# Dense sources for the first eight loads of a decoder layer, and a later place for the bias rows on GpSimd

### Which function is being tuned?

```python
qkv = (x @ w_qkv).reshape(b, t, 3, 16, 64); gate = sigmoid(x @ w_gate)
q, k = elu(q) + 1, elu(k) + 1
out = causal_linear_attention(q, k, v) * gate          # numerator / (denominator + 1e-6)
x = layernorm(x + out.reshape(b, t, 1024) @ w_out)
x = layernorm(x + softmax_attention(x @ W_q + b_q, ctx @ W_k + b_k, ctx @ W_v + b_v) @ W_o + b_o)   # 16 heads of 16
x = layernorm(x + real(ifft(fft(x) @ w_freq)) + bias)
```

### What does the change do?

The host lays out the sources of the first eight loads (`XT0`, `XT1`, `VG00`, `VG01`, `CTX0`, `CTX1`, `KEY`, `VALUE`, 256 KB each) so that each load reads one unbroken block. Before, each of its 128 partitions read 2 KB out of every 4 KB. The destinations and the order of the loads stay. On GpSimd, the clearing of the bias rows, their two loads and the row of ones move behind the maxima of groups 2 and 3.

```diff
-            CTX0: (tb_hi[:, 0], tb_lo[:, 0], raw_ctx[:, 0:512], ctx_turned[:, 0]),
-            KEY: (wx_hi[:, WK], wx_lo[:, WK], k_tiles(raw[:, 0:512]), w_kv[:, 0]),
+            CTX0: (tb_hi[:, 0], tb_lo[:, 0], raw_ctx[:, 0:512], ctx_turned[0]),
+            KEY: (wx_hi[:, WK], wx_lo[:, WK], k_tiles(raw[:, 0:512]), w_kv[0]),
...
-            XT0: (ta_hi[:, 0], ta_lo[:, 0], raw[:, 4096:4608], x_turned[:, 0]),
+            XT0: (ta_hi[:, 0], ta_lo[:, 0], raw[:, 4096:4608], x_turned[0]),
...
-            VG00: (wvg_hi[:, 0, 0], wvg_lo[:, 0, 0], raw[:, 1024:1536], w_vg[0][:, 0]),
+            VG00: (wvg_hi[:, 0, 0], wvg_lo[:, 0, 0], raw[:, 1024:1536], w_vg_first[0]),
...
-            VG1: (wvg_hi[:, :, 1], wvg_lo[:, :, 1], k_tiles(keys_area[:, 0:1024]), w_vg[1]),
+            VG1: (wvg_hi[:, :, 1], wvg_lo[:, :, 1], k_tiles(keys_area[:, 0:1024]), w_vg[0]),
...
+            for grp in range(2, 4):
+                part_maxima(grp)
             after(pool.memset(bias_whole, 0.0))
             for row in (0, LOW_ROW):
                 pool.dma_start(bias_whole[row:row + 1, :], f_bias.unsqueeze(0)).then_inc(bias_landed, 16)
             after(pool.memset(ones_whole, 1.0))
             pool.tensor_copy(ones_parts, ones_whole)
-            for grp in range(2, 5):
-                part_maxima(grp)
+            part_maxima(4)
             pool.wait_ge(bias_landed, 32)
...
-        "w_kv": np.stack([by_partition(by_number(L0_xattn_W_k)), by_partition(L0_xattn_W_v)], 1),
+        "w_kv": np.stack([by_partition(by_number(L0_xattn_W_k)), by_partition(L0_xattn_W_v)]),
+        "w_vg_first": np.concatenate([w[:, :, 0:four] for w in (w_v, w_gate)], 2).transpose(1, 0, 2),
...
+    def rows(a):
+        return np.ascontiguousarray(a.reshape(-1, P, a.shape[-1]))
+    maps = [{"x": np.ascontiguousarray(by_partition(xs[c])), "x_turned": rows(xs[c].T),
+             "ctx_turned": rows(contexts[c].T), **shared} for c in range(n_cores)]
```

More of the change, by code:

```diff
@@ L16, with decoder_kernel @@
 ALL_TERMS = 16 * len(TERMS)
-def decoder_kernel(nc, x, x_turned, ctx_turned, w_kv, w_vg, w_qk, w_out, w_qo, qk_bias, b_v, b_o, w_spec_in, f_bias,
+def decoder_kernel(nc, x, x_turned, ctx_turned, w_kv, w_vg_first, w_vg, w_qk, w_out, w_qo, qk_bias, b_v, b_o, w_spec_in, f_bias,
                    consts, dft, out):
@@ L180, in decoder_kernel @@
         pieces = {
-            CTX0: (tb_hi[:, 0], tb_lo[:, 0], raw_ctx[:, 0:512], ctx_turned[:, 0]),
-            KEY: (wx_hi[:, WK], wx_lo[:, WK], k_tiles(raw[:, 0:512]), w_kv[:, 0]),
-            CTX1: (tb_hi[:, 1], tb_lo[:, 1], raw_ctx[:, 512:1024], ctx_turned[:, 1]),
-            VALUE: (wx_hi[:, WV], wx_lo[:, WV], k_tiles(raw[:, 512:1024]), w_kv[:, 1]),
-            XT0: (ta_hi[:, 0], ta_lo[:, 0], raw[:, 4096:4608], x_turned[:, 0]),
-            XT1: (ta_hi[:, 1], ta_lo[:, 1], raw[:, 4608:5120], x_turned[:, 1]),
-            VG00: (wvg_hi[:, 0, 0], wvg_lo[:, 0, 0], raw[:, 1024:1536], w_vg[0][:, 0]),
-            VG01: (wvg_hi[:, 1, 0], wvg_lo[:, 1, 0], raw[:, 1536:2048], w_vg[0][:, 1]),
+            CTX0: (tb_hi[:, 0], tb_lo[:, 0], raw_ctx[:, 0:512], ctx_turned[0]),
+            KEY: (wx_hi[:, WK], wx_lo[:, WK], k_tiles(raw[:, 0:512]), w_kv[0]),
+            CTX1: (tb_hi[:, 1], tb_lo[:, 1], raw_ctx[:, 512:1024], ctx_turned[1]),
+            VALUE: (wx_hi[:, WV], wx_lo[:, WV], k_tiles(raw[:, 512:1024]), w_kv[1]),
+            XT0: (ta_hi[:, 0], ta_lo[:, 0], raw[:, 4096:4608], x_turned[0]),
+            XT1: (ta_hi[:, 1], ta_lo[:, 1], raw[:, 4608:5120], x_turned[1]),
+            VG00: (wvg_hi[:, 0, 0], wvg_lo[:, 0, 0], raw[:, 1024:1536], w_vg_first[0]),
+            VG01: (wvg_hi[:, 1, 0], wvg_lo[:, 1, 0], raw[:, 1536:2048], w_vg_first[1]),
             QK0: (four_heads(wqk_hi[:], 0), four_heads(wqk_lo[:], 0), queries_keys(raw[:, 2048:3072]), w_qk[0]),
             QK1: (four_heads(wqk_hi[:], 1), four_heads(wqk_lo[:], 1), queries_keys(raw_land), w_qk[1]),
-            VG1: (wvg_hi[:, :, 1], wvg_lo[:, :, 1], k_tiles(keys_area[:, 0:1024]), w_vg[1]),
-            VG2: (wvg_hi[:, :, 2], wvg_lo[:, :, 2], k_tiles(keys_area[:, 1024:2048]), w_vg[2]),
-            VG3: (wvg_hi[:, :, 3], wvg_lo[:, :, 3], k_tiles(raw_ctx), w_vg[3]),
+            VG1: (wvg_hi[:, :, 1], wvg_lo[:, :, 1], k_tiles(keys_area[:, 0:1024]), w_vg[0]),
+            VG2: (wvg_hi[:, :, 2], wvg_lo[:, :, 2], k_tiles(keys_area[:, 1024:2048]), w_vg[1]),
+            VG3: (wvg_hi[:, :, 3], wvg_lo[:, :, 3], k_tiles(raw_ctx), w_vg[2]),
             OUT0: (wout_hi[:, 0:4], wout_lo[:, 0:4], k_tiles(raw_late, 4), w_out[:, 0:4]),
@@ L1239 @@
     shared = {
-        "w_kv": np.stack([by_partition(by_number(L0_xattn_W_k)), by_partition(L0_xattn_W_v)], 1),
-        "w_vg": np.stack([np.concatenate([w[:, :, g * four:(g + 1) * four] for w in (w_v, w_gate)], 2) for g in range(4)]),
+        "w_kv": np.stack([by_partition(by_number(L0_xattn_W_k)), by_partition(L0_xattn_W_v)]),
+        "w_vg_first": np.concatenate([w[:, :, 0:four] for w in (w_v, w_gate)], 2).transpose(1, 0, 2),
+        "w_vg": np.stack([np.concatenate([w[:, :, g * four:(g + 1) * four] for w in (w_v, w_gate)], 2)
+                          for g in range(1, 4)]),
         "w_qk": np.stack([np.stack([w[:, :, e * four:(e + 1) * four] for w in (w_q, w_k)], 2) for e in range(4)]),
@@ L1253 @@
     shared = {name: np.ascontiguousarray(a) for name, a in shared.items()}
-    maps = [{"x": np.ascontiguousarray(by_partition(xs[c])), "x_turned": np.ascontiguousarray(by_partition(xs[c].T)),
-             "ctx_turned": np.ascontiguousarray(by_partition(contexts[c].T)), **shared} for c in range(n_cores)]
+    def rows(a):
+        return np.ascontiguousarray(a.reshape(-1, P, a.shape[-1]))
+    maps = [{"x": np.ascontiguousarray(by_partition(xs[c])), "x_turned": rows(xs[c].T),
+             "ctx_turned": rows(contexts[c].T), **shared} for c in range(n_cores)]
     nc = bacc.Bacc("TRN2", target_bir_lowering=False)
```

### Where does the old version spend its time?

The page is one execution under the profiler, slowest core; times in us unless marked ns, Lnnn a source line. Parts: engine busy times, 40 slices in busy tenths (PEclk is TensorE's granted clock), DMA queues, the critical chain, the costliest instruction groups (busy, mean ns, idle before and its releaser), DMA issues.

```text
span 200.2 us, 3762 instructions; the slowest of 8 cores (198.1 to 200.2 us)
## 1 busy us (share of the span) xinstructions
PE 183.0 (91%) x1413; PEld 137.4 (69%) x1413; DVE 139.9 (70%) x343; ACT 108.3 (54%) x221; POOL 40.6 (20%) x59
## 2 busy tenths in 40 slices
PE   0499999999999999999999998998999999999980
PEld 0378988898898989988889874533555555655640
DVE  0335767878887777658798765998789899362383
ACT  3339944756525453182511538456779777585432
POOL 8100391000000391000450003288003000000000
PEclk9999999999999999999999999999999999999998
DMA  5983089000030099803300013221111000000002
GB/s 91 266 304 125 0 276 348 34 5 2 0 108 0 24 132 124 143 3 103 159 5 0 0 30 79 52 54 27 42 50 48 5 2 1 4 0 3 0 0 105
DMA packets 9234, 13.78 MB, mean 69 GB/s; under 512 B 1280, under 2 KB 6080, under 8 KB 9088
## 3 DMA queue, kind: packets, MB, share of 16 engines
q1 hardware_dynamic: 8624, 13.14, 25.8%
q0 software_dynamic: 160, 0.26, 0.4%
q10 hardware_dynamic: 432, 0.13, 0.3%
HBM read 9.83 MB, written 0.52 MB: 52 GB/s over the span
## 4 chain that ended last, share of the span: by engine, by line
PE 76%; DVE 10%; ACT 3%; POOL 3%; DMA 3%; issue 2%; ACTq 0%; SPq 0%; DVEq 0%; POOLq 0%
PE ps_PJ L246 20%; PE ps_OA L556 7%; PE ps_T L246 6%; DVE rowmax L1174 5%; PE ps_S L330 4%; PE ps_T L545 4%; PE ps_OA L375 3%; PE ps_OB L375 3%; DMA arena<-in_w_vg 3%; PE ps_S L526 3%; PE ps_T L382 2%; PE ps_S L246 2%; PE ps_OB L372 2%; PE ps_S L382 2%; PE ps_PJ L545 2%; PE ps_OA L341 2%
## 5 line engine op out<-in xcount | busy, mean ns | idle before, releaser
L1174 DVE TENSOR_REDUCE rowmax<-ps_S 128x1 f32<-128x512 f32 x43 | 27.9, 681 | 2.6 <-PE ps_S L526 2.6
L970 ACT ACTIVATE arena<-ps_T 128x512 f32<-128x512 f32 x33 | 18.4, 595 | 4.7 <-PE ps_T L545 4.7
L1028 DVE SCALAR_TENSOR_TENSOR arena<-arena 128x512 f32<-128x512 f32 x16 | 11.5, 717 | 7.3 <-ACT arena L846 7.3
L845 ACT ACTIVATE arena<-ps_PJ 128x512 f32<-128x512 f32 x16 | 9.7, 604 | 12.5 <-PE ps_PJ L246 12.5
L545 PE MATMUL ps_T<-arena,keys_area 98*128 98x256 bf16 x86 | 15.9, 273 | 0.4 <-ACT arena L970 0.3
L526 PE MATMUL ps_S<-keys_area,arena 96*128 96x512 bf16 x43 | 16.0, 382 | 0.1
L1174 DVE TENSOR_REDUCE rowmax<-ps_PJ 128x1 f32<-128x512 f32 x21 | 14.3, 680 | 2.0 <-PE ps_PJ L526 2.0
L770 POOL MEMSET keys_area<- 2x8192 bf16 x1 | 6.9, 6919 | 36.9 <-DVE wqk_lo L1023 36.9
L246 PE MATMUL ps_PJ<-ta_hi,wqk_hi 128*128 128x512 f32 x32 | 13.3, 416 | 0.0
L556 PE MATMUL ps_OA<-arena,v 128*32 128x256 f32 x176 | 12.9, 386 | 0.0
L246 PE MATMUL ps_PJ<-ta_lo,wqk_hi 128*128 128x512 f32 x32 | 12.6, 393 | 0.0
(11 more groups left out here) (313 smaller groups left out, 502.0 us busy)
## 6 DMA issues: line engine op xcount, KB each, us to landing
keys_area<-arena SPq DMA_DIRECT2D x12, 128.0 KB, 5.9
arena<-arena SPq DMA_DIRECT2D x22, 64.0 KB, 2.6
keys_area<-in_w_vg SPq DMA_DIRECT2D x2, 512.0 KB, 7.8
keys_area<-in_w_qk SPq DMA_DIRECT2D x2, 512.0 KB, 8.4
arena<-in_w_out SPq DMA_DIRECT2D x2, 512.0 KB, 5.5
arena<-in_w_spec SPq DMA_DIRECT2D x1, 1024.0 KB, 5.0
arena<-in_x_turned SPq DMA_DIRECT2D x2, 256.0 KB, 4.8
arena<-in_w_vg SPq DMA_DIRECT2D x2, 256.0 KB, 6.3
```

The costliest lines, as they stand in the source:

```text
L845: act.activation(e_part[:, side, :], ps[PJ[side]][:], ACT.Exp)
L970: act.activation(probs[n % 3][:, 2 * jj:2 * jj + 2, :], ps[bank][:].rearrange("p (h t) -> p h t", h=2), ACT.Exp).then_inc(evacuated[bank], 1)
L1028: dve.scalar_tensor_tensor(dst, e_part[:, side, :], 1.0, r_part[:, side, :], ALU.min, ALU.add).then_inc(evacuated[PJ[side]], 1)
L1174: dve.tensor_reduce(dst, ps[bank][:], X, ALU.max).then_inc(evacuated[bank], 1)
```

### How fast was the old version?

| | |
|---|---|
| time, median of 3 | 202.29 us (201.88 to 202.45) |
| profiled execution, time | 202.03 us |
| its span, slowest core | 200.2 us (cores 198.1 to 200.2) |
| TensorE busy | 183.0 us (91%) |
| VectorE busy | 139.9 us (70%) |
| ScalarE busy | 108.3 us (54%) |
| GpSimd busy | 40.6 us (20%) |
| chain that ended last | PE 76%, DVE 10%, ACT 3%, POOL 3%, DMA 3% |

### What happened to the run time?

The edit saved 1.5% of the run time.

The kernel with the change takes 198.86 and 199.59 us, 199.2 us in the middle, against 202.23 us (201.88 to 202.45) for the kernel before. The ratio is 0.9854, 95% interval 0.9809 to 0.9899: faster by 1.5%, or 2.95 us (0.0146 x 202.23). Two further executions, of 217.0 and 223.4 us, ran with a granted clock of 0.82 to 0.86 on some cores of one die and are left out.

The account below looks back on a forecast made before the run. The prediction took loads and the first weights' split to bound the first 20 us, TensorE later; 202.3 - 0.2 (dense sources) - 0.5 (bias rows) = 201.6 us, range 200.4 to 202.7 us.

Parts of the forecast that it names:

- the first transfer: Before TensorE's start at 7.79 us: transfer of the first values-and-gate half, 5.89 us, expected to shorten by 0 to 0.6 us.
- the wait for group 2's maxima: TensorE's single 0.6 us wait for GpSimd, expected to go once the bias rows move; 0.5 us counted.
- The dense sources: First loads, dense HBM addresses: gain of 0 to 0.6 us, 0.2 us in the likeliest case.
- the bound of 10%: First values-and-gate transfer: dense addresses save at most 10% of its 5.89 us, that is 0.6 us.
- every microsecond of this transfer moves the whole kernel: At the start: any change in when the first values-and-gate transfer ends was claimed to shift the whole kernel.
- Descriptors stayed alike: First loads: descriptors expected to stay alike, with bytes, issue order and 2 KB per partition unchanged.
- The bias rows: GpSimd, 137.54 to 139.74 us: moving this 2.2 us of preparation from before group 2's maxima gains 0.5 us.
- the moved work fits in GpSimd's idle time: After group 3's maxima: bias preparation from about 146.3 to 148.5 us, before group 4's maxima at 151.73 us.
- The way to the other side: First loads: dense blocks read worse, the 5.89 us transfer takes 1.2 us longer, and the kernel ends at 203.0 us.

### Why was the prediction wrong?

The prediction was 201.6 us, with a range of 200.4 to 202.7 us; the kernel took 199.2 us. The direction and both places were right, the first transfer and the wait for group 2's maxima at L533; both terms were too small, and the cause of the larger one was missed.

**The dense sources were mis-sized: 0.2 us foreseen, about 2 us measured.** This is the main cause of the outcome. With the eight dense sources alone, the bias rows left where they were, the kernel took 202.04 us beside 204.36 us for the kernel before (ratio 0.988), and 202.13 beside 204.15 us on another chip (ratio 0.991), that is 2.4 and 1.9 us less. The prediction took the transfer of the first values-and-gate piece, 5.89 us on the slowest core, as what such a transfer costs and allowed it at most 10%. It did not look at the other cores. On two of them the same transfer took 3.44 and 3.51 us and on a third it was no longer the last thing waited for; on these three TensorE began by 5.41 us, and they ended at 198.1 to 198.7 us. On the five others it began at 7.24 to 8.28 us.

The step that failed is the bound of 10% on what that transfer could lose, which no row supported: it fell by 40%, to 3.54 us. The early cores showed what there was to gain: 2.4 us at the start, and at the end 1.5 us, from the slowest core of all (200.2 us) to the slowest early one (198.7 us). So it was probably too simple that every microsecond of this transfer moves the whole kernel: core 3, with the same granted clock (0.992) as the early cores 1 and 2, began 2.6 us later than they did and ended 1.5 us later in this execution. What could not be read there is that the layout decides between early and late. The runs showed it: five kernels in which both of the first two pieces (turned x, values and gate) had another layout than the 2 KB out of every 4 KB had no core among 40 whose first matmul came after 5.86 us; in six kernels in which at least one of them kept it, it came after 6.5 us on 30 of 48 cores, four to seven of each eight.

The late start is one of the transfers. The first matmul needs 0.52 MB; by 5 us the late cores had received 0.41 to 0.50 MB and the early ones 0.59 to 0.61 MB, and in the changed kernel all eight cores 0.65 to 0.86 MB. On core 6 only 455 KB had come when the transfers paused for 1.2 us; in the changed kernel 791 KB had come before the lull. The Trainium skill (DMA: Bandwidth & Descriptors, "Latency and other measured facts") reports lower rates for copies whose rows stand a large power of two apart, says that a few KB of padding brought the rate back, and calls its explanation, streams that meet in the same memory channels, an inference. Its steps are 512 KB and more, and here they are 4 KB. The direction agrees with the runs here: with rows 4.5 KB apart no core began after 5.73 us. What causes the pause itself no run shows.

**Descriptors stayed alike, as assumed.** The page of the profile counts 9234 packets and 13.78 MB before and after. The Trainium skill (DMA: Bandwidth & Descriptors, "Why a DMA increments its semaphore by 16 and not by 1") says that one descriptor moves one contiguous run of the last dimension; in the first four loads that run is the same 2 KB row in either layout, and the trace agrees with its equal counts of packets. The conclusion drawn from the equal counts, that the time would hardly change, was the error: the same packets took 5.89 us before and 3.54 us after.

**The bias rows were mis-sized: 0.5 us foreseen, 1.3 us (0.7 to 1.9) measured** with their move alone (203.45 beside 204.36 us). The wait for group 2's maxima was found, its end was foreseen, and the moved work fits in GpSimd's idle time as foreseen (144.81 + 0.28 us, with 3.23 us to spare). But the prediction priced it by the wait of the matmuls, 0.6 us, and took another 0.1 us off for VectorE. The row of the weight loads at the same line said 1.1 us. The ends of matmuls are modelled in the profile, so the idle time in front of the next matmul may come out too short; that this is the reason here is likely but not shown. The 1.1 us lies well inside the measured interval, the 0.6 us just outside it. One execution of each kernel fits: core 1, which began at 5.22 us before and at 5.43 us after, ended 1.1 us earlier.

**The way to the other side**, dense blocks that read worse, did not occur in any run.

Part of the start's gain is paid back. From the slowest core before (6) to the slowest core after (1), the first matmul came 2.36 us earlier and the projections 3.17 us, since the first twelve matmuls took 5.04 us and not 5.49 us and the next six 1.40 us and not 1.76 us. The first maxima on GpSimd came 128.56 - 126.12 = 2.44 us earlier, so 0.7 us had been lost by then, in waits such as 0.5 us of TensorE at L375 for VectorE's mask, which the late core of before did not have. With the wait at L533 gone, group 7's maxima came 169.95 - 166.61 = 3.34 us earlier, and the span is 3.2 us shorter (200.2 to 197.0).

**What stays open.** Turned x and values-and-gate piece dense brought every core to an early start, yet the time fell 0.4% only, on another chip than the two runs with all eight dense. One core there waited until 15.77 us for the unchanged queries-and-keys piece. That the context and its weights, in blocks of their own as well, prevent this is the likely reason for the rest. The split of that piece began by 10.91 us on all 40 cores of the five kernels with such context, and after 11 us on 6 of 48 cores of the six kernels without. That is a count over one execution of each kernel; how much time it is worth was not measured. Dense alone, the context and its weights changed nothing (1.0004), as five cores still began late. The kernel with rows 4.5 KB apart, on that same other chip, had no late start and no late queries-and-keys piece either, and brought 0.5%; whether the chip or the layout made the difference to 1% was not tried. The values-and-gate piece in a tensor of its own brought 0.4% (0.1 to 0.6) even with its halves interleaved, so where the tensors lie in memory may have a small part in the gain.

### What carries over to other kernels?

Where the metric is the slowest of several cores that do the same work, compare the chain's first steps on all of them: a step that takes 3.4 us on one core and 5.9 us on another may have that difference to give at its place, and less of it at the end. Improving it on some cores only brings little, since one late core sets the time. For loads at the start that TensorE waits for, give each its own block rather than every other row of a shared one, and do it for all pieces queued together: here the pieces brought at most 0.5% one by one, and about 1% together. Price a short wait of TensorE by the idle time of its weight loads as well as of its matmuls.

### What did the runs show of the hardware that was not expected?

- The second load, 256 KB in rows 2 KB long and 4 KB apart, took 3.44 to 6.38 us from issue to landing in the kernel before, depending on the core. With this load and the turned x in dense blocks it took 3.13 to 3.96 us, with this load alone dense 3.91 to 5.24 us, each where a chain shows it.
- The transfers of core 6 pause once between 2 and 9 us, for 1.2 us before; with the change 791 KB instead of 455 KB had come by then, and a shorter lull was left (0.7 us at 12 to 59 GB/s).
- Dense turned x alone: 1.0006. Dense values-and-gate piece alone: 0.9948. Dense context alone: 1.0004. All together: 0.988 and 0.991. The parts do not add up.
- In the kernel before, TensorE's first twelve 128x512 matmuls on core 6 come in pairs of 0.85 us (the first pair 1.22 us); later six take 1.40 us (0.23 us each). The granted clock reads 1.00 for both stretches: that row does not show this phase.
